# A mixture-of-experts layer: all experts for all tokens, or tokens gathered by expert

**Profile.** The page is one execution under the profiler, slowest core; times in us unless marked ns, Lnnn a source line. Parts: engine busy times, 40 slices in busy tenths (PEclk is TensorE's granted clock), DMA queues, the critical chain, the costliest instruction groups (busy, mean ns, idle before and its releaser), DMA issues.

```text
span 1005.2 us, 15167 instructions
## 1 busy us (share of the span) xinstructions
PE 894.4 (89%) x5573; PEld 659.8 (66%) x5573; DVE 846.0 (84%) x1440; ACT 570.8 (57%) x1034; POOL 431.9 (43%) x414
## 2 busy tenths in 40 slices
PE   7967777777989999999987778899899999999997
PEld 6432323222668888886655557676678889999997
DVE  6699999999884899984889788699987798778886
ACT  5456565656385455535543222566657766667774
POOL 6379999999620112211885345644421111001110
PEclk9979999999998999999999999999989999999999
DMA  7000000000000222200000000100000000000001
GB/s 194 0 1 0 0 1 0 1 0 1 1 1 17 102 82 92 74 1 1 1 2 0 1 1 1 43 2 2 2 2 1 2 22 22 22 22 22 22 1 42
DMA packets 20867, 20.16 MB, mean 20 GB/s; under 512 B 3179, under 2 KB 18553, under 8 KB 20026
## 3 DMA queue, kind: packets, MB, share of 16 engines
q1 hardware_dynamic: 20794, 19.20, 6.3%
HBM read 18.08 MB, written 1.11 MB: 19 GB/s over the span
## 4 chain that ended last, share of the span: by engine, by line
PE 48%; DVE 19%; ACT 5%; issue 3%; POOL 1%; DVEq 0%; ACTq 0%; POOLq 0%
PE ps L1517 17%; PE ps L1510 13%; PE ps L1691 3%; PE ps L1765 2%; PE ps L1898 2%; DVE small L1351 2%; DVE G L1354 1%; PE ps L1844 1%; DVE R L1312 1%; PE ps L1888 1%; PE ps L1565 1%; DVE ps L1317 1%; PE ps L1966 1%; PE ps L1917 1%; DVE ps L1301 1%
## 5 line engine op out<-in xcount | busy, mean ns | idle before, releaser
L1517 PE MATMUL ps<-xhl,whl 128*128 128x512 f32 x960 | 239.2, 398 | 6.0 <-ACT G L582 2.6
L1517 PEld LDWEIGHTS ps<-xhl,whl 128*128 128x128 f32 x960 | 177.1, 190 | 45.0 <-issue 5.9
L846 ACT ACTIVATE G<-ps,w_exp_bi 128x512 f32<-128x512 f32 x128 | 89.9, 702 | 60.1 <-PE ps L1517 51.9
L1510 PEld LDWEIGHTS ps<-R,G 128*128 128x128 f32 x1024 | 118.9, 192 | 5.3 <-DVE G L1395 3.1
L1510 PE MATMUL ps<-R,G 128*128 128x128 f32 x1024 | 119.7, 275 | 2.1 <-DVE G L1395 2.1
L383 POOL TENSOR_TENSOR R<-G,R 128x1024 f32<-128x1024 f32 x43 | 100.6, 2355 | 19.6 <-ACT R L588 16.1
L1021 DVE TENSOR_TENSOR_SCAN R<-ps,R 128x1024 f32<-128x1024 f32 x43 | 97.5, 2277 | 5.7 <-POOL R L392 5.7
L847 ACT ACTIVATE G<-ps,ebs 128x512 f32<-128x512 f32 x144 | 102.0, 708 | 0.0
L1544 PE MATMUL ps<-bc,sel 96*128 96x512 bf16 x128 | 46.8, 394 | 49.8 <-ACT LN L595 22.2
L615 ACT ACTIVATE ps<-G,negA 128x508 f32<-128x508 f32 x128 | 83.3, 689 | 3.0 <-DVE R L1021 2.9
L1395 DVE SCALAR_TENSOR_TENSOR G<-G 128x1024 f32<-128x1024 f32 x64 | 80.8, 1262 | 2.2
(11 more groups left out here) (293 smaller groups left out, 1966.0 us busy)
## 6 DMA issues: line engine op xcount, KB each, us to landing
G<-cw_by_expert SPq DMA_DIRECT2D x6, 1024.0 KB, 4.7
ew<-in_w_dram SPq DMA_DIRECT2D x24, 128.0 KB, 2.2
R<-in_exp_wi_dram SPq DMA_DIRECT2D x8, 256.0 KB, 2.8
R<-in_exp_wo_dram SPq DMA_DIRECT2D x8, 256.0 KB, 3.2
X<-in_x_dram SPq DMA_DIRECT2D x4, 256.0 KB, 5.4
out_dram<-X SPq DMA_DIRECT2D x4, 256.0 KB, 2.3
w_ctxT<-in_ctxT_dram SPq DMA_DIRECT2D x1, 487.5 KB
ew<-in_sw_dram SPq DMA_DIRECT2D x3, 128.0 KB, 2.8
```

The costliest lines, as they stand in the source:

```text
L846: sc.activation(G[:, 0, slot, m * GT:(m + 1) * GT], src, ACT.Exp, bias=exp_bias[m])
L1510: ins = mm(bank(o)[:, 0, b * width:(b + 1) * width], lhs(k, b), rhs(k), start=k == 0, stop=k == ks - 1)
L1517: ins = mm(mix(out) if n == N_WIN1 else out, whl[:, wslot(n), i, m * P:(m + 1) * P], rhs, start=k == 0, stop=k == 2)
```

**Timings so far.**

- time, median of 3: 1009.26 us (1006.37 to 1010.92)
- profiled execution: time, span: 1006.98 us, 1005.2 us
- mean granted TensorE clock: 0.981
- TensorE busy: 894.4 us, 89%
- VectorE busy: 846.0 us, 84%
- ScalarE busy: 570.8 us, 57%
- GpSimd busy: 431.9 us, 43%
- from 840 to 900 us: TensorE, VectorE, ScalarE, GpSimd busy: 60.0, 48.0, 40.3, 5.1 us

**Task.**

```python
delta = jax.nn.softplus(u @ W_delta + b_delta)        # first mixer
...
gate_logits = _ffn(xf, gate_wi, gate_bi, gate_wo, gate_bo)   # selu network, 128 -> 512 -> 128
topv, topi = jax.lax.top_k(gate_logits, K)                   # K = 2 of E = 8
topv = topv / jnp.sum(topv, axis=-1, keepdims=True)
onehot = (topi[..., None] == jnp.arange(E)).astype(x.dtype)
w = jnp.einsum('nk,nke->ne', topv, onehot)
h = jax.nn.selu(jnp.einsum('nh,ehf->enf', xf, exp_wi) + exp_bi[:, None, :])   # f = 512
out_e = jnp.einsum('enf,efh->enh', h, exp_wo) + exp_bo[:, None, :]
out = jnp.einsum('enh,ne->nh', out_e, w)
```

**Change tried.** The last mixture computes only the chosen pairs of token and expert. The normalized rows are stored to DRAM. From the ranks of the gate's values VectorE and TensorE compute on the chip, for each of the 4096 pairs, its place in a list sorted by expert, in which each expert starts at a multiple of 128; counts come from products with matrices of ones, running sums from scans, and the list itself from 32 products of one-hot matrices. The list has at most 39 tiles of 128 rows. For each tile GpSimd gathers 128 rows by an indirect DMA, six tiles ahead; SyncE reads the tile's expert number into a register and loads that expert's first weights (256 KB), four tiles deep; TensorE transposes the rows and multiplies in plain fp32; VectorE adds the bias; ScalarE does Exp and Relu; TensorE reads the expert number as well and multiplies with the second weights, which are all resident; VectorE scales the rows with their weight; and GpSimd scatters them to DRAM by another indirect DMA, to one place for each of a token's two choices. After the last tile both results of every token are read back, added to X and stored.

In the first mixer softplus(x) becomes max(x, 0) + log(1 + exp(-|x|)): ScalarE computes Abs, Exp and Ln, and VectorE the maximum and the sum. ScalarE also takes over three of the five steps that split B and C in bf16 parts. Small constant tables are made by GpSimd in the second stage.

The core of the diff:

```diff
-EB = 8
+EB = 4
+NT = 2 * N // P + E - 1
+AHEAD = 6
+UNUSED = 2 * N
...
+        x_at = lambda i: (flatG[:, 1, i * P:(i + 1) * P] if i < 32 else flatG[:, 2, (i - 32) * P:(i - 31) * P])
+        y_at = lambda i: (LN[:, 1 - i // 16, i % 16 * P:(i % 16 + 1) * P] if i < 32 else flatG[:, 2, (i - 25) * P:(i - 24) * P])
+        u_at = lambda i: flatG[:, 0, i % 2 * GT:(i % 2 + 1) * GT]
+        e_at = lambda i: flatG[:, 0, (2 + i % 2) * GT:(3 + i % 2) * GT]
+        r_at = lambda i: flatG[:, 0, (4 + i % 2) * GT:(5 + i % 2) * GT]
+        xT_at = lambda i: flatG[:, 0, 6 * GT + i % 4 * P:6 * GT + (i % 4 + 1) * P]
+        h_at = lambda i: flatG[:, 2, (4 + i % 3) * GT:(5 + i % 3) * GT]
...
+        xn_dram = nc.dram_tensor("xn_rows", (N, D), F32).ap()
+        y_dram = nc.dram_tensor("y_rows", (2 * N + NT * P, D), F32).ap()
...
-            sp.wait_ge(S["d_out"], NG)
+            wait(sp, "moe_const", 1)
+            sp.dma_start(y_dram[0:2 * N].rearrange("(n p) d -> p n d", p=P), zeros[:].unsqueeze(1).broadcast_to([P, 2 * B, D]))\
+                .then_inc(S["y_zero"], 16)
+
+            def store_xn(g):
+                sp.wait_ge(S["ln_xn_a"], 5 * NG + g + 1)
+                sp.wait_ge(S["ln_xn_b"], 5 * NG + g + 1)
+                sp.dma_start(xn_dram.rearrange("(b t) d -> t b d", t=T)[:, gb(g), :], xn[:, gb(g), :]).then_inc(S["xn_out"], 16)
+
+            for g in range(NG - 1):
+                store_xn(g)
+            sp.wait_ge(S["hd_mm"], B)
             for e in range(E):
-                if e >= 2:
-                    sp.wait_ge(S["down1"], NG * (e - 1))
-                expert1(e % 2, "w_e1b" if e % 2 else "w_e1a", e)
+                sp.dma_start(wo[:, e * H1:(e + 1) * H1].rearrange("p (m n) -> p m n", m=M1), half(a["exp_wo"][e])).then_inc(S["wo_in"], 16)
+            store_xn(NG - 1)
+            wait(sp, "eid_rdy", 1)
+            for i in range(NT):
+                e = sp.value_load(tile_e[0:1, i:i + 1], min_val=0, max_val=E - 1)
+                if i >= 4:
+                    sp.wait_ge(S["up1_mm"], i - 3)
+                sp.dma_start(wi[:, i % 4, :], a["exp_wi"][bass.ds(e, 1), :, :].rearrange("e p n -> (e p) n")).then_inc(S[f"wi_in{i % 4}"], 16)
+            sp.wait_ge(S["y_sent"], 16 * NT)
             for g in range(NG):
-                sp.wait_ge(S["res1"], NG * (E - 1) + g + 1)
+                for k in range(2):
+                    sp.dma_start(y_in(g)[:, k], y_dram[k * N:(k + 1) * N].rearrange("(b t) d -> t b d", t=T)[:, gb(g), :]).then_inc(S[f"y_in{g}"], 16)
+            for g in range(NG):
+                sp.wait_ge(S["res1"], g + 1)
                 sp.dma_start(out.rearrange("b t d -> t b d")[:, gb(g), :], X[:, gb(g), :]).then_inc(S["out_sent"], 16)
-            sp.wait_ge(S["out_sent"], 16 * NG)
+            wait(sp, "out_sent", 16 * NG)
...
-            for e in range(E):
-                split_e1(e)
+
+            def gather(i):
+                if i >= 4:
+                    pool.wait_ge(S[f"x_got{i % 4}"], 16 * (i // 4))
+                gp.indirect_dma_start(x_at(i), None, xn_dram[:, :], bass.IndirectOffsetOnAxis(ap=token[:, i:i + 1], axis=0))\
+                    .then_inc(S[f"x_got{i % 4}"], 16)
+
+            def scatter(i):
+                wait(pool, "y_ev", i + 1)
+                gp.indirect_dma_start(y_dram[:, :], bass.IndirectOffsetOnAxis(ap=goes_to[:, i:i + 1], axis=0), y_at(i), None)\
+                    .then_inc(S["y_sent"], 16)
+
+            wait(pool, "xn_out", 16 * NG)
+            wait(pool, "lst_rdy", 1)
+            for i in range(AHEAD):
+                gather(i)
+            wait(pool, "y_zero", 16)
+            for i in range(NT):
+                if i + AHEAD < NT:
+                    gather(i + AHEAD)
+                scatter(i)
...
-                for m in range(HI):
-                    act.wait_ge(S["dl_mm"], HI * g + m + 1)
-                    sc.activation(dT[:, m, gcols(g)], bank(2 * (g % 2) + m)[:, 0, :], ACT.Softplus,
-                                  bias=w["b_delta"][:, m:m + 1]).then_inc(S["delta"], 1)
+                for ms in ((0, 1),) if g < NG - 1 else ((0,), (1,)):
+                    d = dT[:, ms[0]:ms[-1] + 1, gcols(g)]
+                    for m in ms:
+                        act.wait_ge(S["dl_mm"], HI * g + m + 1)
+                        ins = sc.activation(dT[:, m, gcols(g)], bank(2 * (g % 2) + m)[:, 0, :], ACT.Abs, bias=w["b_delta"][:, m:m + 1])
+                    step(ins)
+                    step(sc.activation(d, d, ACT.Exp, scale=-1.0))
+                    sc.activation(d, d, ACT.Ln, bias=1.0).then_inc(S["sp_log"], len(ms))
                     if g == NG - 1:
-                        b_copy(m)
+                        b_copy(ms[0])
...
-            for i in range(E * NG):
-                e = i // NG
-                if i < 2:
-                    act.wait_ge(S["g_hid"], NG - 1 + i)
-                else:
-                    act.wait_ge(S["hid1"], i - 1)
-                selu(i, i % 2, [ebs[:, 1 + e, m:m + 1] for m in range(M1)],
-                     [w["exp_bi"][:, e, m:m + 1] for m in range(M1)], "up1_mm", "act1")
+            wait(act, "bt_mm", 1)
+            sc.copy(biT[:], bank(4)[0:E * M1, 0, 0:P]).then_inc(S["bt_ev"], 1)
+            wait(act, "ebo_mm", 1)
+            sc.copy(bo_fold[:], bank(0)[0:E, 0, 0:D]).then_inc(S["ebo_ev"], 1)
+            wait(act, "bt_mm", 2)
+            sc.copy(biasT[:].rearrange("p a m -> p (a m)"), bank(4)[:, 0, 0:NT * M1]).then_inc(S["bt_ev"], 1)
+
+            for s in range(NT + 2):
+                i = s - 2
+                if i >= 0:
+                    wait(act, "u_add", i + 1)
+                    if i >= 2:
+                        act.wait_ge(S["hid1"], i - 1)
+                    sc.activation(e_at(i), u_at(i), ACT.Exp, bias=log_la[:, 0:1])
+                    sc.activation(r_at(i), u_at(i), ACT.Relu, scale=SELU_L).then_inc(S["act1"], 1)
+                if s < NT:
+                    wait(act, "t_mm", s + 1)
+                    if s >= 4:
+                        act.wait_ge(S["up1_mm"], s - 3)
+                    sc.copy(xT_at(s), bank(s % 2)[:, 0, 0:P]).then_inc(S["xt_ev"], 1)
...
+            def softplus(g):
+                for m in range(HI):
+                    wait(dve, "sp_log", HI * g + m + 1 if g == NG - 1 else HI * (g + 1))
+                    d = dT[:, m, gcols(g)]
+                    v.scalar_tensor_tensor(d, bank(2 * (g % 2) + m)[:, 0, :], minus_b[:, m:m + 1], d, ALU.max, ALU.add).then_inc(S["delta"], 1)
...
+            rank, chosen = router[:, 2], router[:, 3]
+            lo_w, b_of, a_of, w_of = (per_pair[:, k] for k in range(4))
+            v.tensor_scalar(chosen, rank, 1.5, None, ALU.is_lt).then_inc(S["sel_rdy"], 1)
+            step(v.tensor_scalar(choice[:, 0], rank, 0.5, None, ALU.is_lt))
+            wait(dve, "sel_rdy", 1)
...
+            wait(dve, "cnt_mm", 1)
+            step(v.tensor_tensor_scan(upto[:], restart[:], bank(5)[:, 0, 0:P], 0.0, ALU.mult, ALU.add))
+            total = upto[:].rearrange("p (e b) -> p e b", b=B)
+            step(v.tensor_scalar(per_e_i[:, 0], total[:, :, B - 1], 127.0, None, ALU.add))
+            step(v.tensor_scalar(per_e_i[:, 1], per_e_i[:, 0], -P, None, ALU.bitwise_and))
...
+            step(v.tensor_tensor(place[:], upto[:], bank(5)[:, 0, P:2 * P], ALU.add))
+            step(v.tensor_tensor(at[:], choice[:], place[:].rearrange("p (e b) -> p b e", b=B).unsqueeze(1).broadcast_to([P, 2, B, E]), ALU.mult))
+            step(v.tensor_reduce(a_of.rearrange("p (k b) -> p k b", k=2), at[:], AX.X, ALU.add))
+            step(v.tensor_copy(per_pair_i[:, 0], a_of))
+            v.tensor_scalar(per_pair_i[:, 1], per_pair_i[:, 0], P - 1, None, ALU.bitwise_and)
+            step(v.tensor_scalar(per_pair_i[:, 2], per_pair_i[:, 0], -P, None, ALU.bitwise_and))
+            v.tensor_copy(b_of, per_pair_i[:, 1])
+            step(v.tensor_copy(a_of, per_pair_i[:, 2]))
+            step(v.tensor_tensor(of_tile, tile_at[:].unsqueeze(1).broadcast_to([P, 2 * B, NT]), a_of.unsqueeze(2).broadcast_to([P, 2 * B, NT]),
+                                 ALU.is_equal))
+            v.tensor_tensor(of_tile_vw, of_tile.unsqueeze(2).broadcast_to([P, 2 * B, 2, NT]), vw[:].unsqueeze(3).broadcast_to([P, 2 * B, 2, NT]),
+                            ALU.mult).then_inc(S["a1_rdy"], 1)
+            for j in range(2 * B):
+                v.tensor_scalar(of_pair[:, j], iota[:], b_of[:, j:j + 1], None, ALU.is_equal).then_inc(S["oh_rdy"], 1)
...
+            wait(dve, "lst_mm", 1)
+            listed = bank(1)[:, 0, 0:NT]
...
+            v.tensor_scalar(token[:], per_tile[:, 4], 0.0, None, ALU.max)
+            v.scalar_tensor_tensor(goes_to[:], listed, -1.0, per_tile[:, 3], ALU.add, ALU.add)
+            v.tensor_copy(per_tile[:, 5], bank(1)[:, 0, NT:2 * NT]).then_inc(S["lst_rdy"], 1)
...
+            for s in range(NT + 3):
+                i = s - 1
+                if 0 <= i < NT:
+                    dve.wait_ge(S["up1_mm"], i + 1)
```

(166 more changed lines are left out.)

153 lines of the change are left out of this document (100 added, 53 removed).

**Forecast.** The prediction took TensorE to bound the last layer before and GpSimd's indirect DMAs the tiles after: 819 us start + 110 tiles + 7 pipe drain + 18 way back + 3 softplus = 957 us, range 925 to 992.

**After the run.** Faster: a run takes 4.3% less time than it did.

The changed kernel takes 965.49 us (median of 4; 964.7 to 970.79) against 1010.09 us for the kernel before on the same chip: a ratio of 0.957 (95% interval 0.954 to 0.960), about 45 us less. The profiled execution took 965.87 us; its span is 964.1 us, 41 us less than that of the profiled execution before.

What follows compares the result with a forecast made beforehand.

Steps and rivals of the forecast that it cites:

- TensorE bound the layer before; a tile needs 2.1 us of it: Last layer: TensorE set the pace before, 32 units in 215 us; 39 gathered tiles need 82 us of it.
- GpSimd sets the pace at 2.8 us with two indirect DMAs of 1.4 us: Tile loop: GpSimd issues two indirect DMAs a tile and sets the pace, 110 us for 39 tiles.
- lower bound: GpSimd's smallest arithmetic, 1.07 us for 128x4, stood in for an unpriced indirect DMA: at least 2.1 us a tile.
- The tiles begin near 819 us: Before the tile loop: last top values some 3 us before 799 us, list about 18 us, first gather 4 us.
- Pipe, way back, softplus: Draining the pipe 7 us; last scatter, 2 MB read back and store 18 us; first mixer's longer softplus perhaps 3 us.
- The strongest way to the other side: Tile loop: 2.1 us indirect DMAs or TensorE register-load stalls make tiles 4.3 us, kernel 1015 us; slower given 0.06.

**Why the prediction was right.**

**The main cause.** The kernel is about 45 us faster because the last layer's products need 92 us of TensorE in place of some 214 us: 39 gathered tiles of 128 rows take the place of all eight experts for all tokens. That this leaves 45 us and not some 120 us has three causes that the traces show: 35 us before the first tile (792 to 827 us) in which the list of tokens by expert is made and no expert work is done, a tile pace of 2.9 us where TensorE needs 2.1 us, and 17 us of scatter, read back and store behind the last tile. The softplus part gives nothing: with it alone the kernel took 1008.1 us against 1009.0 us.

**TensorE bound the layer before; a tile needs 2.1 us of it.** Right. TensorE was busy for 214 of the last 220 us before. When the gather of rows was replaced by a plain load, TensorE had no pause in 40 us and the 39 tiles took 78.9 us, 2.05 us each.

**GpSimd sets the pace at 2.8 us with two indirect DMAs of 1.4 us.** The size was right, the mechanism in part. One took 1.0 us (less than the 1.07 us that had been taken as its lower bound) and 0.30 us to the next, so 2.6 us for two, and the pace was 2.9 us. Of the 111.4 us from the first scatter to the last, GpSimd's DMAs and the gaps of 0.30 us took some 94 us, which is the mechanism of the forecast, and its waits, nearly all for VectorE, 18 us. The forecast had the DMAs too dear and the waits at nothing; that the two nearly cancel is luck. The step that was missed: GpSimd's indirect DMAs also delay the other engines. While they follow one another without a pause, what TensorE has finished becomes known late, by up to 4.5 us in the changed kernel and up to 20 us when 30 scatters followed one another. With either of a tile's two indirect DMAs made plain, the late semaphores are gone (of the 117 times that VectorE or ScalarE takes up a product of TensorE, 29 were late by over 0.6 us in the changed kernel, none in these three): 946.0 us with the store on SyncE, 941.6 us with a plain store still on GpSimd, 931.5 us with plain loads of the rows. These three leave out where rows come from or go to, so their times are bounds, not versions. They also lower GpSimd's own work a tile, from 2.6 us to between 1.2 and 2.0 us. No run takes away the late semaphores alone, so how much of the 20 to 34 us is theirs is not shown. Leaving out 35 of 39 weight loads did not help (969.9 us), so it is not DMA bandwidth. Why back-to-back indirect DMAs hold TensorE's semaphores, and not those of VectorE and ScalarE, stays open, and so does why the first seven gathers did not, and why warming TensorE gave nothing in the end.

**The tiles begin near 819 us.** 8 us too early, the largest miss. The ranks came sooner than forecast (792 us, not 796 us), but the list took 31 us, not 18 us. The larger of the two terms that were mis-sized is the 32 products of one-hot matrices that make the list: they were taken as hidden behind VectorE's one-hot rows (6.35 us) and took 13.9 us by themselves. TensorE had been idle for 8.7 us and was granted a clock of 0.50 in that stretch, its level of 1.2 GHz. Kept busy with idle products before, the same passes took 7.3 us at a granted clock of 1.00. The Trainium skill says in "TensorE: Matmul & The Clock Gate", Part 1, that the array's clock is gated by how busy TensorE has been, between 1.2 and 2.4 GHz; the trace agrees, with 217 ns a pass against 115 ns. The other term is VectorE's chain: its operations ahead of the one-hot rows took 15.1 us (792.3 to 807.3 us), so that with the rows and the 2 us behind the products it needed over 23 us, not 18 us.

**Pipe, way back, softplus.** From the first transpose to the last scatter it was 120 us (forecast 117 us for the tiles and the draining of the pipe), behind it 17 us (forecast 18 us). The new softplus was forecast at 3 us and is not measurable: its 16 us of ScalarE, less a table load of 1.3 us, nearly fit in the 13.7 us for which ScalarE had waited there. The misses, +8, +3, -1 and -3 us, add up to the 7 us between the forecast 957 us and the measured span of 964.1 us.

**The strongest way to the other side.** A slower kernel was to come from a tile of 4.3 us, by indirect DMAs of 2.1 us each or by a register load of the expert number that stalls TensorE. The DMAs took 1.3 us each with their gap. The register load of the expert number did not stall TensorE: it takes 0.3 us and runs while earlier passes are under way, and with plain loads TensorE had no pause in 40 us though the register load was still there.

**What to carry to other kernels.**

When work is cut by selecting it on the chip, price three things besides the work: the serial chain that makes the list, now in the open; the way out and back through memory; and the pace of the engine that issues the indirect transfers. Look at what a backlog of indirect DMAs on GpSimd does to the other engines: in a timeline, an idle consumer that starts several us after its producer's recorded end, often just after GpSimd pauses, is the sign. A start won ahead of a loop that is coupled in this way need not reach the end; measure the end.

**What the runs showed of the hardware.**

- While GpSimd issued indirect gathers and scatters with only 0.30 us between them, TensorE's semaphore increments often became known late: 29 of the 117 times that VectorE or ScalarE took up a product in the changed kernel, the longest by 4.5 us, with most of the longest ones 0.8 to 1.0 us after GpSimd's next pause. In a run of 30 scatters the longest delay was 20 us. Runs of indirect gathers alternating with plain stores (up to twelve, with no gap over 0.43 us) did not show it, nor did indirect DMAs with pauses of about 1 us, nor the seven gathers with 0.30 us between them at the start of the loop.
- An indirect DMA of 128 rows of 512 bytes occupied GpSimd for 0.94 to 1.0 us, at times up to 1.5 us; a plain one of 64 KB for 0.58 us.
- After 8.7 us of idle time TensorE ran the list at a granted clock of 0.50, and it ran slowly into the first tiles (0.51 from 823 to 835 us); kept busy it ran the list at a granted clock of 1.00.
